# Attention mixes whose second half, the addition of the normalised rows, moves from VectorE to GpSimd

## The diff under test

The additions leave VectorE's list and become a list of GpSimd's own, ahead of its last loads. They count on a semaphore of GpSimd, for which the projections now wait. TensorE's, VectorE's and ScalarE's lists hold the same steps otherwise, in another order, some of them at another distance in blocks.

```diff
@@ -45,21 +45,22 @@
 
 
 TENSOR_ORDER = """
-    mus:G0+1 V:00+1 V:01+1 V:10+1 T:1 mus:G3+1 mus:G2+1 V:11+1 U:1 G:00+1 G:01+1 P:0+1 G:10+1 O:0+1 G:11+1 khT+1
-    Z:0+2 sd:0+1 Z:1+2 mus:W1+2 mus:W0+2 T:0+1 mus:W3+2 mus:W2+2 mus:K1+2 P:1+1 mus:K0+2 mus:K3+2 U:0+1 mus:K2+2
-    W1+2 mus:R1+2 mus:R0+2 O:1+1 W2:1+2 W2:0+2 sd:1+1 mus:R3+2 mus:R2+2 K:0+2 K:1+2 mus:V1+2 mus:V0+2 R:0+2
-    mus:V2+2 mus:V3+2 R:1+2 mus:G1+2"""
+    sd:1 mus:V2+1 R:0+1 R:1+1 mus:G1+1 mus:G0+1 V:00+1 mus:G3+1 mus:G2+1 V:01+1 V:10+1 T:1 V:11+1 U:1 G:00+1 P:0+1
+    G:01+1 G:10+1 O:0+1 G:11+1 khT+1 Z:0+2 sd:0+1 Z:1+2 mus:W1+2 mus:W0+2 T:0+1 mus:W3+2 mus:W2+2 mus:K1+2 P:1+1
+    mus:K0+2 mus:K3+2 U:0+1 mus:K2+2 mus:R1+2 W1+2 mus:R0+2 O:1+1 W2:0+2 mus:R3+2 mus:R2+2 W2:1+2 K:0+2 K:1+2
+    mus:V1+2 mus:V0+2 mus:V3+2"""
 VECTOR_ORDER = """
-    mult:G3+1 sub:5+1 add:G1+1 mul:3+1 mul:5+1 sub:4+1 mul:0+1 mqt+1 mul:4+1 mul:2+1 d+2 gate:00+1 mask:0+1 Pf:0+1
-    gate:01+1 bn:0+1 aggr:0+1 mul:1+1 gate:10+1 gate:11+1 gs:0+1 norm:0+1 og:0+1 S:0+1 mult:W1+2 mult:W0+2
-    mult:W3+2 mult:W2+2 mult:K1+2 add:W1+2 mask:1+1 add:W0+2 mult:K0+2 Pf:1+1 mult:K3+2 add:K0+2 mult:K2+2
-    add:K1+2 mult:R1+2 mult:R0+2 bn:1+1 add:R0+2 mult:R2+2 mult:R3+2 aggr:1+1 add:R1+2 scan+2 mult:V0+2 mult:V1+2
-    gs:1+1 mult:V2+2 mult:V3+2 add:V0+2 add:V1+2 sub:0+2 S:1+1 norm:1+1 mult:G1+2 og:1+1 mult:G0+2 sub:1+2 sub:2+2
-    add:G0+2 sub:3+2 mult:G2+2"""
+    sub:2+1 mult:G2+1 mult:G3+1 mqt+1 sub:5+1 d+2 sub:4+1 mul:0+1 mul:3+1 mul:4+1 mul:5+1 mul:2+1 gate:00+1
+    mask:0+1 Pf:0+1 gate:01+1 mul:1+1 bn:0+1 aggr:0+1 gate:10+1 gate:11+1 gs:0+1 norm:0+1 og:0+1 S:0+1 mult:W1+2
+    mult:W0+2 mult:W3+2 mult:W2+2 mult:K1+2 mask:1+1 mult:K0+2 Pf:1+1 mult:K3+2 mult:K2+2 mult:R1+2 mult:R0+2
+    bn:1+1 mult:R3+2 mult:R2+2 scan+2 mult:V1+2 mult:V0+2 aggr:1+1 mult:V2+2 mult:V3+2 sub:1+2 gs:1+1 sub:0+2
+    sub:3+2 mult:G1+2 mult:G0+2 S:1+1 norm:1+1 og:1+1"""
 SCALAR_ORDER = """
-    ex:5+1 eq+1 ex:4+1 th:00+1 s:1 th:01+1 th:10+1 th:11+1 grs:0+1 on:0+1 khT+1 z:0+2 z:1+2 ogT:0+1 S:0+1 s:0+1
-    t1+2 dec:0+2 dec:1+2 ku:0+2 k:0+2 k:1+2 grs:1+1 ku:1+2 r:0+2 on:1+1 r:1+2 ex:0+2 v:00+2 S:1+1 v:01+2 ogT:1+1
-    ex:1+2 dc+2 ex:2+2 ex:3+2 v:10+2 v:11+2"""
+    S:1 v:01+1 ogT:1 ex:2+1 v:10+1 ex:4+1 ex:5+1 dc+1 v:11+1 s:1 th:00+1 th:01+1 th:10+1 th:11+1 grs:0+1 on:0+1
+    khT+1 z:0+2 ogT:0+1 S:0+1 s:0+1 z:1+2 t1+2 dec:0+2 dec:1+2 ku:0+2 k:1+2 k:0+2 ku:1+2 eq+2 grs:1+1 ex:1+2 r:0+2
+    r:1+2 on:1+1 ex:0+2 v:00+2 ex:3+2"""
+GPSIMD_ORDER = """
+    add:R1+2 add:V0+2 add:V1+2 add:G0+2 add:G1+2 add:W0+3 add:W1+3 add:K0+3 add:K1+3 add:R0+3"""
 
 MIXES = {"W": (0, 1), "K": (1, 2), "R": (2, 0), "V": (3, 3), "G": (4, 4)}
 KI_AT = (0, 8 * 32, 8 * 96, 8 * 192)
@@ -219,7 +220,7 @@
 SEMS = [
     "d_const", "d_wx", "d_wk", "d_wr", "d_wv", "d_wg", "d_wo", "d_x0", "d_x1", "d_x2", "d_x3",
     "v_stat", "a_rstd", "a_xb", "t_ln", "a_xnT", "v_w1m", "v_init",
-    "v_d", "t_z", "a_z", "t_mus", "v_mix", "v_x", "t_t1", "a_t1", "t_dec", "a_dec", "t_k", "a_k", "t_r", "a_r",
+    "v_d", "t_z", "a_z", "t_mus", "v_mix", "p_x", "t_t1", "a_t1", "t_dec", "a_dec", "t_k", "a_k", "t_r", "a_r",
     "t_v", "a_v", "t_g", "a_th", "v_gg",
     "v_scan", "v_sub", "a_ex", "a_eq", "a_dc", "v_mul", "t_khT", "a_khT",
     "t_P", "v_Pa", "v_Pf", "t_o", "t_sd", "v_S", "a_S", "v_gs", "a_grs", "a_on", "v_og", "t_ogT", "a_ogT", "t_s", "a_s",
@@ -465,6 +466,13 @@
             load(b2e[0:NE, :], da["b2ext"][:, :], "d_ffnc")
             load(tri.ap(), da["tri"][:, :], "d_ffnc", "all")
 
+            for kind, arg, b in walk(GPSIMD_ORDER):
+                j, q = MIXES[arg[0]][0], int(arg[1])
+                x_ = xm[(5 * b + j) % 2][:, 4 * q:4 * q + 4, :]
+                E.wait_ge(S["v_mix"].h, S["v_mix"].latest((b, j, 2 * q), (b, j, 2 * q + 1)))
+                E.tensor_tensor(x_, x_, xnT[:, 4 * q:4 * q + 4, b * W:(b + 1) * W], ALU.add).then_inc(
+                    S["p_x"].h, S["p_x"].tick(b, j, q))
+
             b = NB - 1
             E.wait_ge(S["v_scan"].h, S["v_scan"].at(b))
             E.wait_ge(S["t_z"].h, S["t_z"].latest((b, 0), (b, 1)))
@@ -536,7 +544,7 @@
             def mixed(b, m):
 
                 j = MIXES[m][0]
-                E.wait_ge(S["v_x"].h, S["v_x"].latest((b, j, 0), (b, j, 1)))
+                E.wait_ge(S["p_x"].h, S["p_x"].latest((b, j, 0), (b, j, 1)))
                 return xm[(5 * b + j) % 2]
 
             E.wait_ge(S["v_init"].h, S["v_init"].at("ident16"))
@@ -860,13 +868,6 @@
                                     bank(2, p % 2).rearrange("p (a w) -> p a w", a=2),
                                     dT[:, 2 * p:2 * p + 2, :], ALU.mult).then_inc(
                         S["v_mix"].h, S["v_mix"].tick(b, j, p))
-                elif kind == "add":
-
-                    j, q = MIXES[arg[0]][0], int(arg[1])
-                    x_ = xm[(5 * b + j) % 2][:, 4 * q:4 * q + 4, :]
-                    E.wait_ge(S["v_mix"].h, S["v_mix"].latest((b, j, 2 * q), (b, j, 2 * q + 1)))
-                    E.tensor_tensor(x_, x_, xnT[:, 4 * q:4 * q + 4, b * W:(b + 1) * W], ALU.add).then_inc(
-                        S["v_x"].h, S["v_x"].tick(b, j, q))
                 elif kind == "gate":
                     c2, vh = int(arg[0]), int(arg[1])
                     E.wait_ge(S["a_th"].h, S["a_th"].at(b, c2, vh))
```

## The computation

```python
xn = _layernorm(x)                              # B=8, T=2048, D=1024
# recurrent layer on xn
shifted = jnp.pad(xn, ((0, 0), (1, 0), (0, 0)))[:, :T]
delta = shifted - xn
z = jnp.tanh((xn + delta * mu_x) @ W_x1.T).reshape(B, T, 5, 32)
mus = jnp.einsum('blnr,dnr->blnd', z, W_x2.reshape(D, 5, 32)) + x_bias
r = (xn + delta * mus[:, :, 0]) @ W_r.T
w = jnp.tanh((xn + delta * mus[:, :, 1]) @ A_w.T) @ B_w.T + b_w
k = (xn + delta * mus[:, :, 2]) @ W_k.T
v = (xn + delta * mus[:, :, 3]) @ W_v.T
g = (xn + delta * mus[:, :, 4]) @ W_g.T
# w = -exp(w); per head and token: o = r.(S + u k v), S = exp(w) S + k v
# s = (groupnorm(o) * silu(g)) @ W_o.T
# expert layer on xn: one shared expert and top 2 of 8, D_FF = 4096, gelu
# out = x + s * silu(experts(xn))
```

## The kernel as it stood

| what | value |
|---|---|
| time, median of 3 runs (lowest to highest) | 2681.92 us (2662.97 to 2784.19) |
| the profiled execution's own time | 2675.17 us |
| its span on the slowest core (all cores) | 2673.6 us (2635.4 to 2673.6) |
| TensorE busy over the span | 2255.5 us (84%) |
| VectorE, ScalarE, GpSimd busy | 628.1, 742.3, 833.5 us |
| first matmul of a block's first chunk output, three blocks in a row | at 301.99, 358.36, 415.11 us |

### Its profile

How to read it: one execution, slowest core, us unless ns; L and a number is a source line. 1 busy time by engine, 2 the same in 40 slices (tenths; PEclk the granted TensorE clock), 3 DMA queues, 4 the chain that set the end, 5 groups by cost and what they waited for, 6 DMA issues and landing times.

```text
span 2673.6 us, 39927 instructions; the slowest of 8 cores (2635.4 to 2673.6 us)
## 1 busy us (share of the span) xinstructions
PE 2255.5 (84%) x15362; PEld 1454.2 (54%) x15362; DVE 628.1 (23%) x1083; ACT 742.3 (28%) x1505; POOL 833.5 (31%) x850
## 2 busy tenths in 40 slices
PE   2699999858999999999998989999999999999400
PEld 1455555544666665666665656656666666666200
DVE  3578888721000000000000000000000000000266
ACT  5365566521222222111121222212211122222011
POOL 1000000001300002555554545545555555553121
PEclk9899999978999999999999999999999999999755
DMA  8900910097400004937799982964917987110598
GB/s 204 145 17 17 162 61 17 30 168 168 156 17 16 17 17 78 181 59 140 161 156 158 162 150 40 179 107 75 222 29 135 166 167 158 25 25 17 168 323 278
DMA packets 159366, 305.45 MB, mean 114 GB/s; under 512 B 82550, under 2 KB 85286, under 8 KB 157968
## 3 DMA queue, kind: packets, MB, share of 16 engines
q0 software_dynamic: 124176, 187.34, 40.7%
q1 hardware_dynamic: 35008, 115.56, 13.9%
HBM read 905.54 MB, written 73.92 MB: 366 GB/s over the span
## 4 chain that ended last, share of the span: by engine, by line
PE 77%; DMA 11%; issue 5%; DVE 4%; ACT 2%; another core or an unknown queue 0%; SPq 0%; POOL 0%; DVEq 0%; ACTq 0%; PEldq 0%; POOLq 0%
PE ps L782 31%; PE ps L757 31%; DMA out<-arena 4%; DMA arena<-wall,arena 4%; PE ps L629 3%; PE ps L698 3%; PE ps L533 2%; DMA arena<-x 1%; PE ps L579 1%; PE ps L653 1%; PE ps L564 1%; PE ps L566 1%; PE ps L739 1%; DMA s_scr<-arena 1%; DMA arena<-s_scr 1%
## 5 line engine op out<-in xcount | busy, mean ns | idle before, releaser
L512 POOL DMA_INDIRECT arena<-wall,arena x736 | 730.0, 992 | 974.6 <-PEq L763 551.9
L757 PE MATMUL ps<-arena 128*128 128x256 bf16 x7936 | 889.4, 273 | 78.3 <-PE ps L757 52.2
L782 PE MATMUL ps<-arena 128*128 128x512 bf16 x3968 | 887.8, 384 | 26.5 <-PE ps L757 13.7
L757 PEld LDWEIGHTS ps<-arena 128*128 128x128 bf16 x7936 | 769.1, 98 | 204.6 <-issue 115.6
L1331 ACT ACTIVATE arena<-ps,arena 128x256 bf16<-128x256 f32 x992 | 413.6, 471 | 1471.9 <-PE ps L757 1425.3
L782 PEld LDWEIGHTS ps<-arena 128*128 128x128 bf16 x3968 | 388.4, 99 | 507.5 <-issue 65.9
L1104 DVE COPY arena<-ps 128x512 f32<-128x512 f32 x124 | 77.0, 684 | 906.6 <-PE ps L782 848.9
L1094 DVE COPY arena<-ps 128x1024 bf16<-128x1024 bf16 x46 | 29.7, 686 | 861.5 <-PE ps L739 861.4
L444 POOL DMA_DIRECT2D arena<-wall x8 | 4.3, 547 | 517.4 <-PE ps L629 463.2
L629 PE MATMUL ps<-arena 128*128 128x512 bf16 x512 | 117.2, 379 | 1.4 <-DVE arena L868 1.1
L859 DVE TENSOR_TENSOR arena<-ps,arena 128x512 bf16<-128x512 f32 x160 | 104.7, 684 | 32.4 <-PE ps L579 30.9
(11 more groups left out here) (163 smaller groups left out, 1157.0 us busy)
## 6 DMA issues: line engine op xcount, KB each, us to landing
ys_d<-arena SPq DMA_DIRECT2D x46, 512.0 KB
arena<-x SPq DMA_DIRECT2D x32, 512.0 KB, 10.7
arena<-wall POOLq DMA_DIRECT2D x8, 2048.0 KB
arena<-xs_d SPq DMA_DIRECT2D x23, 512.0 KB
arena<-wall,arena POOLq DMA_INDIRECT x736
s_scr<-arena SPq DMA_DIRECT2D x16, 512.0 KB, 3.3
ysh_d<-arena SPq DMA_DIRECT2D x16, 512.0 KB
arena<-ysh_d SPq DMA_DIRECT2D x16, 512.0 KB, 9.3
```

Of the source, the lines that this page charges most:

```text
L512: E.indirect_dma_start(out=ring[q][:, a * 2048:(a + 1) * 2048], out_offset=None, in_=wrows, in_offset=rows(wrows, u32(idx_w)[:, k, q * NA ...
L757: ins = E.matmul(hbank(u)[:, f % 2 * G:f % 2 * G + G], w_[:, fi, c, :], rhs, start=(c == 0), stop=(c == NC_ - 1))
L782: ins = E.matmul(out, Hb[:, f, th * 128:(th + 1) * 128], w_[:, fi, dh * 512:(dh + 1) * 512], start=(f == 0 and kind == "D"), stop=(f == 31))
```

## Forecast, written ahead of the run

TensorE was taken to bound the attention, about 450 of 2,674 us. Perhaps 10 of 32 us of its waits would go, some given back by the extra engine crossing: 2,670 us, 8 times in 10 between 2,635 and 2,712.

## On the chip

New time over old: 1.0187, so slower.

The changed kernel took 2748.12 us in the median of its runs (2720.61 to 2825.73), the kernel before 2676.36 us. Runs in which a part of the chip was slowed down are left out of every ratio. Here it is 1.0187, with a 95% interval of 1.0125 to 1.0249: slower by 1.9%, with 2% inside the interval.

A forecast was written before the change was run, and what follows sets the result against it.

The forecast's parts named there:

- VectorE falls from 47 to about 40 us: Attention blocks: ten additions of 681 ns leave VectorE for GpSimd, 6.8 us less VectorE time a block.
- Relieved VectorE and the new orders should remove perhaps a third of its 32 us of waits: Attention, all blocks: of TensorE's 32 us of waits that VectorE releases, 10 us should go, some given back.
- The last addition of each mix is exposed: Attention: GpSimd additions of some 2 us delay five mixes in eight blocks, 53 us; slower by over 2%: 0.14.
- the hold-up: Attention: GpSimd and VectorE hold each other up on the same memory, an alternative within the 53 us slower case.

## Afterwards

### Why the prediction was wrong

The prediction gave 2,670 us, at most 2,712, and a change within 2% the chance of 0.78. The changed kernel took 1.019 times the time of before (1.0125 to 1.0249), 2720.61 us in its quickest run: beyond the range, and on the border of 2%. It expected a small gain; what came was a loss.

**The main cause.** Additions on GpSimd and VectorE's instructions with both operands in SBUF take turns. VectorE was busy for 47.14 us in a block before and for 41.4 with the additions left out, so they are worth 5.7 us of it. About 4.5 of these came back as standing still: it was busy for 45.87 us in the changed kernel, and for 41.38 when GpSimd filled buffers in place of adding. The new step orders have no room for that where it falls. The held-up subtraction stands ahead of the scores in a row of VectorE instructions without a gap; it lost 1.94 us, and TensorE then waited 2.03 us for the scores. Under these orders, with VectorE at some 41 us, a block took 57 to 58 us and the kernel 0.994 or 0.998 of the time of before; with it at 45 to 48 us the blocks looked at took 62.7 to 62.8 us. Additions on GpSimd into a buffer of their own, for which TensorE waits in the last block alone, kept 42.4 of the 46.9 us that the attention lost (means of the eight cores). The additions put back on VectorE under the new orders lost 36.7 us of attention with no GpSimd beside them (ratio 1.0179), mostly in waits for multiplications (21.8 us). So it is not the engine's busy time alone that sets the loss, but also what the time delays.

**"VectorE falls from 47 to about 40 us."** This is the first step that failed. It counted what VectorE hands over and not what the new neighbour takes; VectorE stayed at 45.87 us. The smaller part of the miss is the count itself: ten times 681 ns are 6.8 us, but two additions in a row show 1.28 us, and all ten 5.7. The larger part, 4.5 us, is the standing still: a four-element instruction took 2.08 us instead of 0.16, a short subtraction 2.35 instead of 0.41, a multiplication by the norm's weights 1.33 instead of 0.69, once each in a block.

The Trainium skill, "SBUF — State Buffer", section "Who interferes with whom", states that a VectorE instruction with two SBUF inputs contends with a GpSimd instruction that reads SBUF, and not with one that only writes. The traces agree: the subtraction took 2.35 us beside an addition and 0.41 beside a fill, and the multiplication with a PSUM operand stayed at 683 ns.

**"Relieved VectorE and the new orders should remove perhaps a third of its 32 us of waits."** This failed too. With the additions left out altogether the kernel took 0.9977 of its time under the old orders and 0.9982 under the new, neither distinguishable from 1, and the attention was shorter by 0.6 and 0.7 us, not by 10. In the changed kernel TensorE's waits rose, from 46.1 to 68.7 us. VectorE was busy for 47 of 56 us before, but its load was not what TensorE's waits for it hung on: the longest, for the gate before the transposes of the keys, stayed at 14.2 us under the old orders without any additions.

**"The last addition of each mix is exposed: 5 x 1.3 x 8 = 53 us, about 2,730 us."** This was named as the strongest way to slower. (As written the product is 52; 53 comes with 1.32 for 1.3.) The addition's price was guessed right, some 2 us (2.12 measured), and so was the hold-up. The path was another. With the old step orders and the additions on GpSimd they were exposed, 39.9 us of TensorE's waits and a ratio of 1.0141; the new orders hide them. There the loss came as 22.6 us more of waits, the largest of them for VectorE's results, and 15.8 us more for projections, run in part at the lower clock: sixteen matmuls took 6.18 us at a granted 0.66 behind a 2 us wait, and 3.62 at 1.00 before. That 53 lies near the 46.9 us lost is luck. The range stopped at 2,712 us, short of that case.

**What stays open.** Which moves in the new orders took VectorE's room wasn't tried. One candidate stands in the diff: TensorE's first scores of a block (`P:0`) come one gate projection earlier than before. Nor was another placement of the additions on VectorE under the new orders tried.

### What to carry to other kernels

Before work goes from VectorE to GpSimd, count the receiving side's price on both: how many of VectorE's instructions read two SBUF operands while GpSimd would read its own, and what of them lies ahead of TensorE's next step. Relief for an engine is worth what leaving its work out brings, and a run without that work tells it before anything is moved (here 0.998). An order laid out for a lighter engine has to be judged by the load that the engine then really has.

### What was not expected of the hardware

- An addition of 128 x 1024 in bf16 takes 2.12 us on GpSimd (median) and 0.68 on VectorE, 3.1 times as long. The Trainium skill, "GPSIMD Engine Reference", section "4.1 Engine selection", puts two-input operations at about twice VectorE's time; here the measurement decides.
- The length of a held-up instruction says nothing of its own work: four elements took 2.08 us, and an addition caught behind a scan 3.98 us. Two fills beside the same instructions kept to 1.84 us.
- VectorE's busy time counts its standing still. At 45.87 us a block it looked nearly as loaded as before, with 88 instructions cut to 78.
